# Half of a tile's first output half moved ahead of the convolution's transposes

### Which function is being tuned?

```python
h = _L0_tok_ref(x, L0_tok_W, L0_tok_b)                 # (16, 512, 1024)
h = h + _L0_attn_ref(_layernorm(h), ...)
h = h + _L0_ffn_ref(_layernorm(h), W, bias, A, Bf, coeffs, scales)

# _L0_attn_ref: h = x @ Win.T + bin, DIM 128, then four times:
    y = silu(layernorm(h, l1w, l1b))
    y = sconv(y, pr + 1j * pi, lr + 1j * li)           # a scan over the sequence
    h = h + y * scl
    y = layernorm(h, l2w, l2b)
    y = silu(y @ w1.T + b1_) @ w2.T + b2_
    h = h + y
# then layernorm(h) @ Wout.T + bout
# _L0_ffn_ref: x @ W.T + bias + the low-rank update, 1024 x 1024
```

### Which lines change?

In every step that has dense products, the products of the chunks 0 to 3 of the first output half (twelve of 24) now stand ahead of the transposes of the convolution's normalised input, and the other twelve stay behind the transposes. Before, this was so in the steps k < 2 alone. In the steps k = 0 and 1 nothing changes, nor in the last round, which has no transposes there. No other engine's instructions change.

```diff
--- before.py
+++ after.py
                     dense = r.end_mm(k)
                     if r.ffn_first(k):
                         z_ffn()
-                    if dense and r.last(k):
+                    if dense:
 
                         end_half(0, 0, VC if r.ffn_first(k) else VC // 2)
                     if r.layers:
                         z_conv()
                     if r.ffn(k) and not r.ffn_first(k):
                         z_ffn()
                     if dense and not r.ffn_first(k):
-                        end_half(0, VC // 2 if r.last(k) else 0)
+                        end_half(0, VC // 2)
                     if r.last(k) and not r.ffn_first(k):
                         z_last()
```

### What did one profiled run look like?

How to read it: one execution, slowest core, us unless ns; L and a number is a source line. 1 busy time by engine, 2 the same in 40 slices (tenths; PEclk the granted TensorE clock), 3 DMA queues, 4 the chain that set the end, 5 groups by cost and what they waited for, 6 DMA issues and landing times.

```text
span 1935.9 us, 20277 instructions
## 1 busy us (share of the span) xinstructions
PE 1536.3 (79%) x6669; PEld 778.7 (40%) x6669; DVE 1351.6 (70%) x3209; ACT 511.6 (26%) x688; POOL 936.6 (48%) x975
## 2 busy tenths in 40 slices
PE   8810251683789988998889898989998899899999
PEld 4310120231344444444444444444444444455444
DVE  3723541575868886888688868886888688878643
ACT  2020110232322332233223323332333223232300
POOL 3458310655556555655565556555655566322100
PEclk9855566796899999999999999998999899999999
DMA  9977633767467636763676367636763676100011
GB/s 303 318 150 168 192 132 132 144 123 134 81 137 142 120 76 138 147 121 79 130 146 122 78 131 148 123 76 129 147 121 80 129 147 121 34 22 28 28 44 44
DMA packets 83792, 235.42 MB, mean 122 GB/s; under 512 B 8668, under 2 KB 20196, under 8 KB 82792
## 3 DMA queue, kind: packets, MB, share of 16 engines
q0 software_dynamic: 40576, 151.01, 44.0%
q1 hardware_dynamic: 34648, 78.92, 10.8%
q10 hardware_dynamic: 8464, 4.20, 0.8%
HBM read 196.35 MB, written 54.55 MB: 130 GB/s over the span
## 4 chain that ended last, share of the span: by engine, by line
POOL 28%; PE 26%; DVE 22%; issue 14%; DMA 6%; ACT 4%; POOLq 0%; DVEq 0%; another core or an unknown queue 0%; ACTq 0%; SPq 0%
POOL G L428 10%; PE TF L765 6%; PE FW L619 4%; DVE ezT L1102 3%; POOL rs_c L394 3%; POOL rs_f L394 3%; DVE st_c L946 3%; ACT ezT L589 3%; POOL conv L452 3%; DMA G<-comb,idx_sb 2%; PE FO L747 2%; PE FO L749 2%; PE FO L748 2%; DVE AR L1097 2%; DVE conv L1115 2%
## 5 line engine op out<-in xcount | busy, mean ns | idle before, releaser
L428 POOL DMA_INDIRECT G<-comb,idx_sb x224 | 381.8, 1704 | 253.2 <-DMA G<-comb,idx_sb 108.2
L747 PE MATMUL FO<-we,ezT 128*128 128x512 f16 x1024 | 389.3, 380 | 0.0
L748 PE MATMUL FO<-we,ezT 128*128 128x512 f16 x1024 | 389.1, 380 | 0.0
L749 PE MATMUL FO<-we,ezT 128*128 128x512 f16 x1024 | 389.0, 380 | 0.0
L765 PE MATMUL TF<-fg,w 128*128 128x512 f32 x512 | 257.4, 627 | 0.0
L619 PE MATMUL TC<-ident,conv 128*128 128x128 f32 x512 | 81.4, 283 | 216.0 <-DVE conv L957 200.6
L540 ACT ACTIVATE conv<-TC,par 128x512 f32<-128x512 f32 x64 | 49.7, 777 | 600.0 <-PE TC L619 600.0
L1115 DVE TENSOR_TENSOR_SCAN conv<-sm,conv 128x512 f32<-128x512 f32 x128 | 176.3, 1417 | 15.9 <-POOL conv L451 15.9
L584 ACT ACTIVATE fg<-F1a,b1p,sm 128x512 f32<-128x512 f32 x128 | 99.4, 776 | 329.5 <-PE F1a L679 329.1
L392 POOL TENSOR_TENSOR ve_c<-mv_c,eps_t 128x4 f32<-128x4 f32 x64 | 13.8, 215 | 346.3 <-DVE mv_c L952 335.8
L619 PEld LDWEIGHTS TC<-ident,conv 128*128 128x128 f32 x512 | 63.8, 145 | 265.4 <-DVE conv L957 152.3
(11 more groups left out here) (216 smaller groups left out, 2787.3 us busy)
## 6 DMA issues: line engine op xcount, KB each, us to landing
comb<-tok_wt SPq DMA_DIRECT2D x4, 4100.0 KB
G<-tok_w SPq DMA_DIRECT2D x16, 1024.0 KB, 15.5
out<-AR SPq DMA_DIRECT2D x64, 256.0 KB, 2.5
out<-oh SPq DMA_DIRECT2D x64, 256.0 KB, 5.3
we<-ffn_wt SPq DMA_DIRECT2D x4, 1024.0 KB, 7.7
G<-comb,idx_sb POOLq DMA_INDIRECT x224, 7.1
w<-w1t SPq DMA_DIRECT2D x1, 1024.0 KB, 11.3
ptab<-fz ACTq DMA_DIRECT2D x4, 256.0 KB, 9.8
```

Source lines behind the costliest of these rows:

```text
L428: nc.gpsimd.indirect_dma_start(G[:, t % RING, :], None, comb, bass.IndirectOffsetOnAxis(ap=idx_sb[:, t, q:q + 1].bitcast(u32), axis=0), co ...
L747: mm(FO[:, o], zh, we[:, v, 0, o], start=v == 0, stop=False)
L748: mm(FO[:, o], zh, we[:, v, 1, o], start=False, stop=False)
L749: last = mm(FO[:, o], zl, we[:, v, 0, o], start=False, stop=v == VC - 1)
```

### How fast was the old version?

| what | value |
|---|---|
| median of 3 runs | 1938.1 us (1932.2 to 1944.17) |
| the profiled execution's own time | 1937.73 us |
| its span | 1935.9 us, mean granted clock of TensorE 0.901 |
| busy share of the span | PE 79%, DVE 70%, POOL 48%, ACT 26% |
| step k = 6 of round 3, SiLU to SiLU (1008.0 to 1029.5) | 21.5 us, PE busy 20.55 us, granted clock 1.00 |
| step k = 3 of the same round (933.0 to 960.0) | 27.0 us, PE busy 22.57 us, granted clock 0.87 |
| step k = 4 (960.0 to 985.0) | 25.0 us, PE busy 22.41 us, granted clock 0.93 |
| the 24 products of a first half in k = 6 | first start 1008.23, last start 1013.20 |
| SiLU of the convolution in k = 5 | start 984.77, 0.78 us long, so done at 985.55 |
| idle time of PE ahead of the TC transposes, whole span (page) | 216.0 us, of it 200.6 us put down to the normalisation on DVE |

### What was predicted before the run?

The prediction took the chain closing each step, from TC turn through SiLU, rotation and end rstd to FW turn, as the bound. Delay of 12.8 us a round, 90 us in seven, plus 5 us for the clock gave 2033 us, range 1990 to 2060.

### Faster or slower?

The edit cost 5.7% of the run time.

The changed kernel takes 2043.17 us (median of 4 runs, 2036.1 to 2055.33) against 1935.44 us for the kernel before beside it (4 runs). The ratio is 1.057, with a 95% interval of 1.0534 to 1.0605: slower by 5.7%.

The account below looks back on a forecast made before the run.

Parts of the forecast that it names:

- the idle time ahead of the TC transposes in the page is not in the steps that change: TensorE ahead of the TC transposes: the page's 200.6 us lie in start and round 0; six steady steps wait 0.2 us.
- each moved product delays the chain by its pace: Ahead of the TC transposes: products start every 0.216 us, so twelve delay k = 3, 4, 6, 7 by 2.6 us each.
- the new wait turns up at the FW turn: TensorE ahead of the end part's transposes: its work stays the same and its wait there, 0.95 us before, grows.
- the steps k = 2 and 5 pay less: Two gathers ahead of POOL's rotation give 1.4 us slack, leaving 1.2 us of 2.6 us in each of these steps.
- the longer holes lower the granted clock: TensorE: longer holes may lower its granted clock, for an estimated 5 us more.
- The strongest way to the other side: TensorE's 90% busy queue sets the step; products fill 0.8 us waits: 34 us less, 1904 us; faster by over 1%: 0.04.

### Why was the prediction right: the delay fell on the chain that sets the step?

The main cause: the products were put ahead of the TC turn (the transposes of the convolution's normalised input), for which TensorE was already the last to arrive. In most steps the transposes' results reach SiLU, POOL's rotation products, the end normalisation and the FW turn (the transposes of the end part, further on in TensorE's queue) with almost no slack, so TensorE's 2.59 us of moved work came back as a delay of the step. Of the 94 us that the two traces show between the first SiLU of round 1 and the last of round 7, 78 us are this delay, and 16 us are a slower TensorE behind the longer wait. The runs show the main cause from both sides. With the twelve products right behind the TC turn instead of right ahead of it the kernel took 1940.39 us against 1936.9 us (ratio 1.0021, interval 0.9989 to 1.0054), though they were still split off and ahead of the TF turn; with them ahead of both turns it took 2043.17 us against 1935.44 us.

- **That the idle time ahead of the TC transposes in the page is not in the steps that change** was right. It was 216.0 us before and 212.2 us after. A group of the page sums over the whole span. Of the 200.6 us that the page of the kernel before puts down to the normalisation, 199.1 us lie ahead of the first SiLU of round 1, where no dense product runs, and 1.5 us in the rounds 1 to 7. The kernel before, PE's waits from 0 to 461.67 us:

```profile
PE TC L619 <- DVE conv L957: 199.1, 7, 56.4
```

- **That each moved product delays the chain by its pace** was right. Twelve products made the way from the turn of cy (the transposes of the convolution's output) to the next SiLU longer by 2.59 us; with six products moved it was 1.29 us, and the kernel took 1986.95 us.
- **That the new wait turns up at the FW turn** was right. In rounds 1 to 7 it grew from 85.0 to 171.9 us, and POOL's wait for the SiLU from 24.6 to 109.1 us. The two traces, waits from the first SiLU of round 1 to the last of round 7 (us in total, times, longest), first before, then after:

```profile
PE FW L619 <- DVE AR L1097: 85.0, 42, 4.9
...
POOL conv L451 <- ACT conv L540: 24.6, 29, 2.4
```

```profile
PE FW L619 <- DVE AR L1097: 171.9, 42, 7.1
...
POOL conv L451 <- ACT conv L540: 109.1, 38, 5.0
```

- **That the steps k = 2 and 5 pay less, since POOL is still issuing a second gather when the SiLU is done,** was right, and the slack was under-sized: 1.4 us a step by the prediction, 1.8 and 1.5 us measured. The steps k = 6 and 7, counted without slack, gave back another 0.4 and 0.3 us, and k = 2 was delayed by 2.2 us and not 2.6. With the products moved in these two steps alone the kernel took 1954.37 us, 16 us more for 14 steps. The delay less its slack was counted as 90 us in the prediction; the traces show 106 us less 28 us, so 78 us.
- **That the longer holes lower the granted clock** was right in kind and mis-sized: an estimated 5 us in the prediction, 16 us in the traces, read as the longer way from the FW turn to the turn of cy, which has no wait in it. With twelve extra products put into the hole, work that only keeps TensorE busy, the kernel took 2014.45 us (ratio 1.039) against 2043.17 us (ratio 1.057), and that way fell from 40.5 to 37.5 us a round over k = 2 to 7, below the 38.2 us of the kernel before. In step k = 6 of round 3 the FW turn went from 1.97 back to 1.09 us. The Trainium skill, page "TensorE: Matmul & The Clock Gate", Part 1, says that the array's clock is gated by how busy the engine has been recently and drops to 1.2 GHz when it has been idle; the trace agrees in that step, with the turn nearly twice as long behind a hole of 3.38 us. A longer hole did not always cost: in k = 7 it grew from 0.91 to 3.38 us, and the way behind it stayed at 5.66 us.

The two mis-sized terms nearly cancelled: 90 + 5 us predicted, 78 + 16 us between the SiLUs of rounds 1 to 7 in the traces. The medians lie 107.7 us apart, and 7 us more of that is in the profiled pair outside these rounds, most of it in the start, which the change does not touch; the rest is the spread of the runs. That the forecast, 95 us more, comes this near to the measured 107.7 us is in part luck.

The strongest way to the other side, that TensorE's queue at 90% busy sets the step and that the products would fill its waits for the input of the feed-forward transposes (TF), fell. The prediction had priced it at 0.8 us in each of 42 steps, 34 us, but the waits it read hold those 0.8 us once in six steps, which makes some 6 us. In the rounds 1 to 7 those waits went from 11.3 to 6.1 us, a gain of 5 us, and the products that left the place behind the transposes left a hole ahead of the FW turn, where TensorE's wait grew by 87 us.

### What carries over to other kernels?

Before independent work is put ahead of an instruction, read who arrives last at it in the steady steps. If the engine that would do the work is itself the last one, every product moved there is a delay for whoever waits for the result, less the slack that this one has. An engine can be 90% busy and still have work that costs nothing in one place of its queue (here behind the TC turn, where a wait follows) and its full length in another. Put independent work where the engine waits, or right behind the hand-over, and not ahead of it; and take the idle time from a window of steady steps, since a group of the whole page may draw all of it from the start.

### What did the runs show of the hardware?

- Work can pay by the clock alone. Twelve useless products a step made the changed kernel about 29 us faster in its median (2043.17 to 2014.45 us; 14 us in the rounds 1 to 7 of the profiled pair), as the granted clock of the steps k = 5 and 6 of round 3 went from 0.87 and 0.93 to 1.00.
- Holes did not cost in proportion to their length. With six products moved, the holes ahead of the FW turn had means of 2.0 to 5.2 us and the way behind them was as long as with twelve and 3.2 to 6.5 us. In a step this way took either 5.66 us or 7.0 us and more, with nothing between. It was the longer one in 17 of 41 steps in the kernel before, in 22 with twelve products moved, in 28 with six and in 12 with the hole filled. With six products it took 7.33 to 7.35 us in the step k = 5 of the rounds 1 to 6, behind holes of 2.0 to 2.6 us; with twelve it took 5.66 us in k = 7 of the rounds 1 to 6, behind 3.3 to 3.4 us. So the length of this one hole does not decide it; what does stays open here.
- The spread of the runs mostly goes with the granted clock. The changed kernel took 2036.1 and 2038.04 us at a mean clock of 0.887 and 0.89, 2048.3 and 2055.33 us at 0.881 and 0.88; with six products it took 1977.84 us at 0.900 and 1996.15 us at 0.890. With the hole filled it did not show: 2011.42 and 2018.22 us both had 0.908.
- The two scans of step k = 6 took 3.46 us in the changed kernel and 2.45 us before; the group's mean rose from 1417 to 1663 ns. They now start at 1048.26, while POOL's second rotation product runs (1048.20 to 1049.46); before they started 0.5 us behind its end. The Trainium skill, page "SBUF — State Buffer", section "SBUF: two separate sides", says that a DVE operation with two SBUF inputs and a GpSimd operation that reads SBUF exclude each other on a shared port pair; the 1.01 us more fits that, though no run here took the overlap away by itself. It did not set the time of this step: the scans were done 1.12 us before the end rstd for which DVE waited.

First before, then after:

```profile
1010.02 1.26 POOL L452 TENSOR_TENSOR conv<-conv,sinT 128x512 f32<-128x512 f32 x1
1011.80 2.45 DVE L1115 TENSOR_TENSOR_SCAN conv<-sm,conv 128x512 f32<-128x512 f32 x2
```

```profile
1048.20 1.26 POOL L452 TENSOR_TENSOR conv<-conv,sinT 128x512 f32<-128x512 f32 x1
1048.26 3.46 DVE L1115 TENSOR_TENSOR_SCAN conv<-sm,conv 128x512 f32<-128x512 f32 x2 [0.17 <-POOL conv L451]
```
